# The output projection of a gated scan block: fp32 products replaced by three fp16 products on split operands, in a new order

## The edit

The output weights and u are each kept as a high and a low fp16 half, and each fp32 matmul becomes three fp16 matmuls. Output blocks 0 and 1 are computed together: tiles 0 to 2 of u for both, then tile 3 for both. Blocks 2 and 3 follow one by one. ScalarE makes the high half of u, VectorE the low half (`high_u`, `low_u`), with a scale per image that comes from the greatest magnitude of the scan's output (`y_bound`, a reduction over 128x2048 values per head; `y_everywhere`, one matmul; `u_scale`, a few small operations in the front). The fp32 u now stays in the gate's buffer `gt` until it is split. The output weights are loaded later, into two tiles of `x1`, and split there, and the first loads of these two tiles wait for that.

```diff
-        out_w = sb("out_w", [P, KT, C])
+        out_w = sb("out_w", [P, 2, KT, C], F16)
...
-        u = u_xs[:, 0:KT * HALF].rearrange("p (k n) -> p k n", k=KT)
+        u = u_xs[:, 0:KT * HALF].bitcast(F16).rearrange("p (a k n) -> p a k n", a=2, k=KT)
...
-                sp.dma_start(out_w[:, :, :], t["out_w"].rearrange("(k p) o -> p k o", p=P)).then_inc(s_wp, 16)
...
+                if isinstance(b, int) and b == 0:
+                    sp.wait_ge(s_outlo, 1)
+                    for m in range(NH):
+                        load_x1(b, m)
...
+                if isinstance(a, int) and a == 0:
+                    sp.wait_ge(s_idx, 1)
+                    sp.dma_start(w_stage[3], t["out_w"].rearrange("(k p) o -> p k o", p=P)).then_inc(s_w[3], 16)
...
+            def y_everywhere(c):
+
+                pe.wait_ge(s_ydiag, c + 1)
+                if isinstance(c, int) and c == 0:
+                    pe.wait_ge(s_bmax, 2)
+                nc.tensor.matmul(p_ps[:, 0:P], ones[:, :], y_diag[:, :], start=True, stop=True).then_inc(s_yall, 1)
...
                     for m in range(KT):
+                        if c is not None and m == 2:
+                            y_everywhere(c)
...
-                    after(pe, *c_free(c, use))
-                    for kt in range(KT):
-                        pe.wait_ge(s_u, ((c * NN + n) * KT + kt + 1) * 2)
-                        mm = nc.tensor.matmul(c_ps[c_bank(c, use)][:, :], out_w[:, kt, m * P:(m + 1) * P], u[:, kt, :],
-                                              start=kt == 0, stop=kt == KT - 1)
-                    mm.then_inc(c_ready, 1)
+                    if m == 1:
+                        return
+                    group = (0, 1) if m == 0 else (m,)
+                    for part in ((0, KT - 1), (KT - 1, KT)):
+                        for mm in group:
+                            use = n * C_PERN + C_OUT + mm
+                            if part[0] == 0:
+                                after(pe, *c_free(c, use))
+                            cols = slice(mm * P, (mm + 1) * P)
+                            out = c_ps[c_bank(c, use)][:, :]
+                            for kt in range(*part):
+                                pe.wait_ge(s_ulo, (c * NN + n) * KT + kt + 1)
+                                nc.tensor.matmul(out, out_w[:, 0, kt, cols], u[:, 0, kt, :], start=kt == 0, stop=False)
+                                nc.tensor.matmul(out, out_w[:, 0, kt, cols], u[:, 1, kt, :], start=False, stop=False)
+                                last = nc.tensor.matmul(out, out_w[:, 1, kt, cols], u[:, 0, kt, :], start=False, stop=kt == KT - 1)
+                            if part[1] == KT:
+                                last.then_inc(c_ready, 1)
...
+            def high_u(c, n, m):
+
+                nm = (c * NN + n) * KT + m
+                if n == 0 and m == 0:
+                    act.wait_ge(s_ymax, c + 1)
+                act.wait_ge(s_u, nm * 2 + 2)
+                if m == 0:
+                    if n:
+                        act.wait_ge(c_ready, c_at(c, n * C_PERN - 1))
+                    else:
+                        after(act, c_ready, c_at(c - 1, C_LAST - 1) if final(c) else c * C_USES)
+                nc.scalar.activation(u[:, 0, m, :], gt[:, m % 2, :], ACT.Identity, scale=u_in[:, 0:1]).then_inc(s_uhi, 1)
...
+                    if m:
+                        high_u(c, n, m - 1)
...
+                    if m == 0:
+                        high_u(c, n, KT - 1)
...
-                                         bias=out_b[:, m:m + 1]).then_inc(c_out[c_bank(c, use)], 1)
+                                         bias=out_b[:, m:m + 1], scale=o_back[:, 0:1]).then_inc(c_out[c_bank(c, use)], 1)
...
+            def split_out():
+
+                dve.wait_ge(s_outhi, 1)
+                V.scalar_tensor_tensor(w_split[3][1], w_stage[3], w_in[:, 3:4], w_split[3][0], ALU.mult, ALU.subtract).then_inc(s_outlo, 1)
+
+            def bias_bound():
+
+                V.tensor_reduce(b_max[:, :], in_b[:, :], AX.X, ALU.max, apply_absolute_value=True).then_inc(s_bmax, 1)
+
+            def mixing_bound():
+
+                dve.wait_ge(s_ball, 1)
+                V.scalar_tensor_tensor(z_max[:, :], w_back[:, 1:2], 16384.0 * WMAX, p_ps[:, 0:1], ALU.mult, ALU.add).then_inc(s_bmax, 1)
+
+            def y_bound(b, h):
+
+                for use in range(B_USES - 2, B_USES):
+                    dve.wait_ge(*b_done(b * NH + h, use))
+                V.tensor_reduce(y_abs[:, h:h + 1], xp[:, h, :, 0:DH], AX.XY, ALU.max, apply_absolute_value=True).then_inc(s_yabs, 1)
+                if h == NH - 1:
+                    dve.wait_ge(s_yabs, (b + 1) * NH)
+                    after(dve, s_yall, b)
+                    V.tensor_tensor(y_max[:, :], y_abs[:, 0:1], y_abs[:, 1:2], ALU.max).then_inc(s_yin, 1)
+                    dve.wait_ge(s_yin, b + 1)
+                    V.tensor_scalar(y_diag[:, :], ident, y_max[:, :], None, ALU.mult).then_inc(s_ydiag, 1)
+
+            def u_scale(c):
+
+                if isinstance(c, int) and c == 0:
+                    mixing_bound()
+                    dve.wait_ge(s_bmax, 2)
+                else:
+                    dve.wait_ge(s_uhi, c * NN * KT)
+                    dve.wait_ge(s_x1, c * NN * KT)
+                dve.wait_ge(s_yall, c + 1)
+                V.tensor_reduce(u_in[:, :], p_ps[:, 0:P], AX.X, ALU.max).then_inc(s_yk, 1)
+                dve.wait_ge(s_yk, c * 4 + 1)
+                V.tensor_scalar(u_in[:, :], u_in[:, :], 1.0, 1.0 / 32768.0, ALU.add, ALU.mult).then_inc(s_yk, 1)
+                dve.wait_ge(s_yk, c * 4 + 2)
+                V.tensor_tensor(u_back[:, :], u_in[:, :], z_max[:, :], ALU.mult).then_inc(s_yk, 1)
+                dve.wait_ge(s_yk, c * 4 + 3)
+                V.reciprocal(u_in[:, :], u_back[:, :])
+                V.tensor_tensor(o_back[:, :], u_back[:, :], w_back[:, 3:4], ALU.mult).then_inc(s_yk, 1)
+                dve.wait_ge(s_yk, c * 4 + 4)
+                V.memset(gate_v[:, :], 0.0).then_inc(s_ymax, 1)
+
+            def low_u(c, n, m):
+
+                dve.wait_ge(s_uhi, (c * NN + n) * KT + m + 1)
+                V.scalar_tensor_tensor(u[:, 1, m, :], gt[:, m % 2, :], u_in[:, 0:1], u[:, 0, m, :], ALU.mult, ALU.subtract).then_inc(s_ulo, 1)
...
+                    if a is not None and scale_for is not None and m == 2:
+                        u_scale(scale_for)
...
                     for q in range(G // 2):
                         add_skip(b, h, q)
+                    y_bound(b, h)
...
-                    V.tensor_tensor(u[:, m, :], c_ps[c_bank(c, use)][:, :], gt[:, m % 2, :], ALU.mult).then_inc(c_out[c_bank(c, use)], 1)
+                    V.tensor_tensor(gt[:, m % 2, :], c_ps[c_bank(c, use)][:, :], gt[:, m % 2, :], ALU.mult).then_inc(c_out[c_bank(c, use)], 1)
+                    if m:
+                        low_u(c, n, m - 1)
                     dve.wait_ge(*c_done(c, use))
                     dve.wait_ge(*c_done(c, use - C_TR + C_RES))
-                    V.tensor_tensor(u[:, m, :], u[:, m, :], rt[:, m % 2, :], ALU.add).then_inc(s_u, 2)
+                    V.tensor_tensor(gt[:, m % 2, :], gt[:, m % 2, :], rt[:, m % 2, :], ALU.add).then_inc(s_u, 2)
                 else:
                     m = slot - KT
...
+                    if m == 0:
+                        low_u(c, n, KT - 1)
```

More of the change, by code:

```diff
@@ L135, in build @@
         in_w = sb("in_w", [P, 2, KT, 3 * C], F16)
-        out_w = sb("out_w", [P, KT, C])
+        out_w = sb("out_w", [P, 2, KT, C], F16)
         last_w = sb("last_w", [P, 2, KT, C], F16)
-        w_max = sb("w_max", [P, 3])
-        w_in = sb("w_in", [P, 3])
-        w_back = sb("w_back", [P, 3])
+        w_max = sb("w_max", [P, 4])
+        w_in = sb("w_in", [P, 4])
+        w_back = sb("w_back", [P, 4])
+        b_max = sb("b_max", [P, 1])
+        z_max = sb("z_max", [P, 1])
+        y_abs = sb("y_abs", [P, NH])
+        y_max = sb("y_max", [P, 1])
+        u_back = sb("u_back", [P, 1])
+        u_in = sb("u_in", [P, 1])
+        o_back = sb("o_back", [P, 1])
+        y_diag = sb("y_diag", [P, P])
         dbc_w = sb("dbc_w", [P, KT, NH * NDBC])
@@ L208, in build @@
         u_xs = sb("u_xs", [P, 2 * (N + 2)])
-        u = u_xs[:, 0:KT * HALF].rearrange("p (k n) -> p k n", k=KT)
+        u = u_xs[:, 0:KT * HALF].bitcast(F16).rearrange("p (a k n) -> p a k n", a=2, k=KT)
         xs = u_xs[:, :].rearrange("p (a n) -> p a n", a=2)
-        dbc_t = u[0:P // 2 + NH * NDBC, 0, :]
+        dbc_t = u_xs[0:P // 2 + NH * NDBC, 0:HALF]
         gr = sb("gr", [P, 4 * HALF])
@@ L232, in build @@
                    xn[:, :, :, :].rearrange("p a k n -> p (a k n)").bitcast(F32).rearrange("p (k o) -> p k o", k=KT),
-                   yg[:, :, :])
+                   yg[:, :, :],
+                   x1[:, 0:NH, :].rearrange("p a n -> p (a n)").rearrange("p (k o) -> p k o", k=KT))
         w_split = ((in_w[:, 0, :, 0:C], in_w[:, 1, :, 0:C]), (in_w[:, 0, :, C:], in_w[:, 1, :, C:]),
```

(75 more changed lines are left out.)

## The computation

```python
y = y_h.reshape(Bsz, d_inner, H, W)
y = y * jax.nn.silu(gate) + res
return jax.nn.silu(jnp.einsum('oc,bchw->bohw', out_proj_w, y) + out_proj_b[None, :, None, None])
...
x = x + _L0_conv_ref(_gn(x), ...)
x = x + _L1_conv_ref(_gn(x), L1_conv_weight, L1_conv_bias)
```

## Where the time went without the edit

| what | value |
|---|---|
| median of 3 timed runs | 1431.34 us (1429.6 to 1432.34) |
| the profiled execution | 1430.74 us, span 1428.9 us |
| TensorE (PE) busy | 1236.8 us, 87% of the span |
| VectorE (DVE) busy | 807.6 us, 57% |
| ScalarE (ACT) busy | 714.6 us, 50% |
| GpSimd (POOL) busy | 430.5 us, 30% |
| output projection (L807), fp32 | 229.6 us busy, 512 records |
| mean granted TensorE clock | 0.934 of full speed |

### One profiled run, no edit

How to read it: one execution, slowest core, us unless ns; L and a number is a source line. 1 busy time by engine, 2 the same in 40 slices (tenths; PEclk the granted TensorE clock), 3 DMA queues, 4 the chain that set the end, 5 groups by cost and what they waited for, 6 DMA issues and landing times.

```text
span 1428.9 us, 16076 instructions
## 1 busy us (share of the span) xinstructions
PE 1236.8 (87%) x5453; PEld 632.4 (44%) x5453; DVE 807.6 (57%) x1193; ACT 714.6 (50%) x977; POOL 430.5 (30%) x451
## 2 busy tenths in 40 slices
PE   1875648899989999999999998999999988987997
PEld 0342423455445454555345454545345544552442
DVE  5854666456565756655564756665574543564233
ACT  3353525544674375645673376536564465425334
POOL 0052625302712074203712082205511162106200
PEclk9976768999999999999999999999999998997998
DMA  6216334110743038200842056202821073201102
GB/s 241 79 40 222 112 117 119 46 43 16 263 115 89 1 136 256 59 29 24 281 108 67 0 179 212 78 10 87 275 71 48 12 249 84 78 30 59 30 1 87
DMA packets 83168, 144.81 MB, mean 101 GB/s; under 512 B 25504, under 2 KB 58288, under 8 KB 80944
## 3 DMA queue, kind: packets, MB, share of 16 engines
q1 hardware_dynamic: 69392, 109.46, 24.3%
q0 software_dynamic: 12288, 34.68, 7.4%
q10 hardware_dynamic: 1440, 0.05, 0.1%
HBM read 92.19 MB, written 51.98 MB: 101 GB/s over the span
## 4 chain that ended last, share of the span: by engine, by line
PE 42%; issue 17%; POOL 13%; DVE 11%; ACT 9%; DMA 7%; SPq 1%; ACTq 0%; DVEq 0%; POOLq 0%
PE c_ps L807 12%; POOL rows L1690 7%; PE c_ps L631 6%; PE c_ps L633 6%; PE c_ps L632 6%; DMA x<-in_x 4%; POOL yg L1631 3%; POOL gate_p L1688 2%; PE b_ps L778 2%; PE b_ps L779 2%; PE a_ps L631 1%; DMA rows<-rows_sb,idx_a 1%; ACT decay L999 1%; PE a_ps L632 1%; PE a_ps L633 1%
## 5 line engine op out<-in xcount | busy, mean ns | idle before, releaser
L807 PE MATMUL c_ps<-u_xs,out_w 128*128 128x512 f32 x512 | 229.6, 601 | 4.2 <-ACT gr L1039 3.7
L631 PE MATMUL c_ps<-xn,in_w 128*128 128x512 f16 x448 | 171.1, 382 | 14.0 <-ACT gr L1039 11.4
L632 PE MATMUL c_ps<-xn,in_w 128*128 128x512 f16 x448 | 170.8, 381 | 0.0
L633 PE MATMUL c_ps<-xn,in_w 128*128 128x512 f16 x448 | 170.8, 381 | 0.0
L1690 POOL DMA_INDIRECT rows<-rows_sb,idx_a x128 | 151.8, 1186 | 33.5 <-issue 28.8
L1631 POOL DMA_INDIRECT yg<-y_rows,idx_c x128 | 148.9, 1163 | 37.8 <-issue 37.1
L807 PEld LDWEIGHTS c_ps<-u_xs,out_w 128*128 128x128 f32 x512 | 97.2, 192 | 120.2 <-issue 105.3
L1058 ACT ACTIVATE gr<-c_ps,out_b 128x512 f32<-128x512 f32 x64 | 44.0, 687 | 202.1 <-PE c_ps L807 202.1
L631 PE MATMUL a_ps<-decay,in_w 128*128 128x512 f16 x256 | 104.3, 407 | 32.0 <-ACT u_xs L977 16.8
L1610 POOL TENSOR_TENSOR rs<-gv,cst 128x4 f32<-128x4 f32 (+1 forms) x11 | 15.0, 1361 | 375.7 <-DVE gv L1292 375.7
L1661 POOL TENSOR_TENSOR w_own<-w_end,cst 128x256 f32<-128x256 f32 x16 | 9.9, 621 | 351.5 <-DVE w_end L1439 351.5
(11 more groups left out here) (215 smaller groups left out, 2372.7 us busy)
## 6 DMA issues: line engine op xcount, KB each, us to landing
xp<-rows SPq DMA_DIRECT2D x16, 1092.0 KB, 7.4
xa<-in_x SPq DMA_DIRECT2D x8, 2048.0 KB, 9.8
y_rows<-xp SPq DMA_DIRECT2D x16, 1024.0 KB, 4.6
x<-in_x SPq DMA_DIRECT2D x28, 512.0 KB, 5.1
rows_sb<-c_rows SPq DMA_DIRECT2D x56, 256.0 KB, 4.7
out<-x SPq DMA_DIRECT2D x28, 512.0 KB, 3.0
xn<-in_in_w SPq DMA_DIRECT2D x1, 2048.0 KB, 7.7
rows<-rows_sb,idx_a POOLq DMA_INDIRECT x128
```

The lines of the kernel that those rows point to most:

```text
L631: nc.tensor.matmul(out, w[:, 0, kt, cols], hi[kt], start=kt == 0, stop=False)
L632: nc.tensor.matmul(out, w[:, 0, kt, cols], lo[kt], start=False, stop=False)
L633: mm = nc.tensor.matmul(out, w[:, 1, kt, cols], hi[kt], start=False, stop=kt == KT - 1)
L807: mm = nc.tensor.matmul(c_ps[c_bank(c, use)][:, :], out_w[:, kt, m * P:(m + 1) * P], u[:, kt, :], start=kt == 0, stop=kt == KT - 1)
```

## Measured

Change in run time: +0.52%.

The changed kernel took 1438.09 us (median of 4 runs, 1436.68 to 1439.71) against 1430.47 us before (4 runs, 1429.27 to 1432.34): the ratio is 1.0052, with a 95% interval of 1.0035 to 1.007. It is slower by half a per cent.

The account below looks back on a forecast made before the run. The prediction took TensorE to pace mixing, with VectorE ending the second halves of loop passes. Gains of 17.8 us over the images less about 4 at the start left 14 us: 1418 us, range 1403 to 1435 (8 in 10).

Parts of the forecast that it names:

- TensorE does pace the mixing: In mixing, TensorE sets the pace; three fp16 products save at most 3.5 us per half, 56 us over 16 halves.
- The forecast stall of 1.5 to 2 us in each half: In mixing, u's last tile reaches TensorE late behind VectorE's scan steps: 1.5 to 2 us per half, bounded by the order.
- the second half of a loop pass gains nothing while VectorE adds statistics: Second half of a loop pass: VectorE's chain takes 2.65 us per block, no less than TensorE's new 2.59, so no gain.
- The last image: Image 7, with no scan beside it, gains 6.4 us.
- The step that failed first: Passes of images 0 and 6: image 0 gains 1 us like images 1 to 4; image 6, without statistics, about 3.4.
- The forecast was 1 us for each of images 1 to 4: Loop passes: each gains 1.5 us in its first half, nothing in its second, and loses 0.4 in the front.
- the rest of the pass: In the front, the scale's small operations, some 1.2 us, fit only partly into an idle 0.82, losing 0.4 us.
- Image 5: The pass in which image 5 is mixed gains about 3 us.
- The cost of splitting the output weights: At the start, splitting the output weights and holding back two loads costs about 4 us.
- these reductions fall where VectorE has time: The magnitude reductions for the bound fall where VectorE has time; no separate cost was given.
- The strongest case for slower: VectorE truly limits the loop; about 3 us more per pass over six passes, half given back at the end: 1440 us.

## Looking back

### Why the prediction was wrong

**The main cause.** The shorter products are a gain, and splitting u gave all of it back and more. With the three fp16 products alone (u written as fp16 by the add itself, constant scale, same order, same split of the weights at the start) the kernel took 1398.88 us, 32 us below the 1431.02 us of the kernel before. With the high halves on ScalarE and the bound added it took 1415.39 us, and with the low halves on VectorE added as well, which is the change, 1438.09 us. So the low halves cost 22.7 us. The bound costs 9.4 us (the change with a constant scale took 1428.67 us), and about 7 us are left for the high halves, by subtraction and if the costs add up: 16.5 less 9.4. Together 39 us, against a gain of 32. By passes, images 0 and 6 carry 8.3 and 8.5 us of it, images 1 to 5 between 2.7 and 5.7 each, image 7, with no scan beside it, 0.2, and the start 3.6 (the change less the run with the products alone, one profiled execution each).

**What held.** TensorE does pace the mixing, a half's 16 fp32 matmuls of 0.87 us do become 48 of 0.2155 us, and TensorE lost 43.5 us of busy time. The forecast stall of 1.5 to 2 us in each half is there, 1.57 us in most first halves and 1.21 in the second ones, and it is for tile 2, not tile 3 (the passes of images 0 and 6 apart): the new order hides the wait for tile 3. Its worth was underrated: with the output blocks computed one by one the changed kernel took 1461.08 us. The second wait alone cost 0.9 us there in a first half (20.7 us against 19.8), and in ten of the sixteen halves TensorE's clock fell to its lower level, which cost 1.4 to 1.7 us more in each of those of images 1 to 5. That the second half of a loop pass gains nothing while VectorE adds statistics also held: that stage went from 17.3 to 17.0 us, and the norm that follows it came no sooner. It isn't the statistics alone, though: with the three products and no splits the same stage took 15.7 us. The last image, with no scan beside it, gained 6.6 us where 6.4 were forecast.

The ratio of fp32 to fp16 agrees with the Trainium skill, "FP8 and Floating Point Precision", section "TensorE Precision Notes", which says that a true fp32 matmul makes 4 passes through the array: 0.87 us is 4.0 times 0.2155.

**The step that failed first: images 0 and 6.** The prediction took image 6 for one without statistics that gains 3.4 us, and image 0 for an ordinary one that gains 1. They lost 6.2 and 7.0 us. In their passes the scan steps come two slots later, and this was not read from the program. Counted from the start of the pass, VectorE's add of tile 3 already comes 3.8 us later than before (image 0) and 3.7 us later (image 6). The bound makes 2.8 and 1.6 us of this: with the constant scale the add comes that much sooner. Then VectorE has link, two decay products and a scaling, 6.6 us, between tile 3's add and its low half, and TensorE stands still for 5.2 us. At the end of the same VectorE chain stands the scan's mask, and it is 6.8 us later than before in both passes: from tile 3's add to the mask the chain went from 12.9 to 16.0 us, the low half and a wait for TensorE being in it. Moving the two splits of tile 3 ahead of the scan's work left the kernel at 1437.93 us: the chain came down to 14.4 us, but TensorE then waits 4.9 us for the mask, and the matmuls behind this wait lost 1.8 to 2.6 us to a lower clock. So the place in the order is not the cause by itself. In these two passes VectorE sets the pace from tile 3 to the mask, and a faster TensorE meets it: even the three products alone, without splits and bound, gained only 1.3 and 2.3 us there, and TensorE waited 3.7 us for the mask. The clock adds to it. After the 5.2 us without work the next six fp16 matmuls start 0.43 us apart, not 0.2155, that is at the lower of its two levels (1.2 GHz). The scan's output in the run with the splits moved is slow in the same way after its 4.9 us. The Trainium skill, "TensorE: Matmul & The Clock Gate", section "What's actually happening", says that the array runs at 1.2 GHz after idling and at 2.4 GHz once it has been busy, and the trace agrees.

**The loop passes.** The forecast was 1 us for each of images 1 to 4, and they gave 0.4. Small terms make the difference: the first halves gained 1.35 us (1.5 forecast), the second halves nothing (as forecast), and 0.9 us went into the rest of the pass (0.4 forecast). The size of the largest term was hidden in this sum: the low halves cost each of these images 2.7 to 3.3 us, and the waits for tile 2, 1.57 and 1.21 us, are gone in the run without them. Image 5 gained 4.2 us (3 forecast).

**The start.** The cost of splitting the output weights was given as 4 us. In fact 5.8 us were lost before the first mixing. With the constant scale 2.8 of these remain, so about 3 are the bound's: two reductions of 2.29 us, of which the second stands ahead of the statistics that end the stage. The prediction said that these reductions fall where VectorE has time, and that failed here. A further 2.7 us of the bound's cost came with image 0: without the bound that pass took 151.3 us, and 154.0 with it. One visible piece is the matmul that spreads the maximum for image 0. It waits 5.3 us for a small VectorE operation that comes after the convolutions of two tiles in the same front, and TensorE's input projection stands behind it.

**The sum.** Forecast: 17.8 us gained less 4, that is 14 us faster. The two profiled executions differ by 6.4 us the other way. Of the 20 us between them, 17.6 lie in images 0 and 6 (1 and 3.4 forecast gained, 7.0 and 6.2 lost), 1.8 at the start, 2.3 in images 1 to 4, and images 5 and 7 give 1.4 back. The strongest case for slower in the prediction, that VectorE is the limit of every pass, was not it either: the loss sits in two passes and the start, while images 1 to 4 together gained 1.7 us and images 5 and 7 much more. That its 1440 us lies near the measured 1438.09 is luck.

### What to carry to other kernels

A faster product pays only where the engine that feeds it has room. Price the whole of the conversion on the other engines (here 0.71 us of ScalarE and 0.75 us of VectorE per 128x512 tile, and a reduction of 2.29 us per head) and place each piece in every variant of the pass, above all in those at the start and end where the program puts the same steps in other slots. If an operand arrives late, do first what doesn't need it: taking two output blocks together up to the last tile was worth 23 us here, and by estimate more than half of it because without the second wait TensorE kept its clock. When a wait is removed by reordering and the time doesn't move, look for the same producer behind the next wait.

### What the runs showed of the hardware

- A pause of about 5 us cost TensorE its clock here. After 5.17 us of waiting the six fp16 matmuls from 1227.86 on started 0.40 to 0.43 us apart, against 0.2155 before the pause, and the 16 small matmuls behind them took 1.94 us, against 1.07 in the kernel before. The windows view of the changed kernel shows the granted clock (the column behind POOL):

```profile
1222.00:1228.00 6.00, 0.83 (x5) 0.23 (x3) 5.76 (x4) 0.00 (x0) 5.10 (x3) 0.80 0.54 135
1228.00:1232.00 4.00, 4.00 (x22) 1.18 (x20) 1.74 (x3) 0.78 (x1) 0.95 (x1) 0.50 0.99 217
1232.00:1236.00 4.00, 3.50 (x23) 1.95 (x16) 3.97 (x2) 3.25 (x7) 0.00 (x0) 0.95 0.04 11
```

  So the wait of 5.2 us costs TensorE some 2 us more: 1.3 on the six matmuls and 0.9 on the small ones. The kernel before had a drop of its own a little earlier in this pass (granted clock 0.63 from 1208 to 1212 us, four fp32 matmuls in 5.40 us where the next four took 3.60).

- Two short waits close together can cost the clock too, and the same two need not. With the output blocks computed one by one, TensorE waited 1.57 and, three matmuls later, 1.32 us in the first half of a pass. With image 2 the next matmuls started 0.43 us apart, with image 3 0.2155, behind the same two waits. In the change, with only the first of the two waits, the matmuls of these halves stayed at 0.2155.

- ScalarE's silu from PSUM took 0.69 us with a bias per partition alone (687 ns, x64, before) and 0.78 us once it also read its scale from a tile (776 ns, x64, after), with the same 128x512 elements. That is 0.09 us on each of 64 operations that the change added without a new instruction. The Trainium skill, "ScalarE: Activation LUTs", section "What ACT_TABLE_LOAD costs", says that each such operand read per partition adds about 93 ns; the 89 ns here agree.
